# A graph layer on one core: the experts' bias sum as one bf16 product, and four key-value blocks taken from on-chip tiles

**Profiler page.** How to read it: one execution, slowest core, us unless ns; L and a number is a source line. 1 busy time by engine, 2 the same in 40 slices (tenths; PEclk the granted TensorE clock), 3 DMA queues, 4 the chain that set the end, 5 groups by cost and what they waited for, 6 DMA issues and landing times.

```text
span 2511.3 us, 46715 instructions
## 1 busy us (share of the span) xinstructions
PE 2388.7 (95%) x14755; PEld 2021.9 (81%) x14756; DVE 1749.6 (70%) x5958; ACT 1733.3 (69%) x5570; POOL 1701.5 (68%) x1782
## 2 busy tenths in 40 slices
PE   6589899999999999999999999999999999999997
PEld 6446688888888888888888888888888888888885
DVE  7344677777777777777777767777777677777753
ACT  4246577776777777777777677777776777777762
POOL 1276377777777777777777777777777777777600
PEclk9999999999999999999999999999999999999998
DMA  8885355555555555555555555555565555555500
GB/s 269 228 282 153 90 167 158 151 172 147 154 170 147 172 151 152 171 147 155 168 147 176 147 153 171 147 159 165 147 177 147 154 169 147 164 160 150 143 11 5
DMA packets 180708, 392.23 MB, mean 156 GB/s; under 512 B 57660, under 2 KB 116136, under 8 KB 173672
## 3 DMA queue, kind: packets, MB, share of 16 engines
q0 software_dynamic: 84880, 257.04, 36.4%
q1 hardware_dynamic: 87608, 117.31, 15.2%
q10 hardware_dynamic: 7968, 14.83, 2.0%
HBM read 367.65 MB, written 21.39 MB: 155 GB/s over the span
## 4 chain that ended last, share of the span: by engine, by line
PE 78%; DVE 16%; issue 3%; DMA 2%; ACT 1%; SPq 0%; DVEq 0%; ACTq 0%
PE bank_agg L912 18%; PE bank_d L1026 11%; PE bank_agg L933 8%; PE bank_d L999 7%; PE bank_d L1006 7%; PE bank_d L933 6%; PE bank_extra L1026 3%; PE bank_d L856 3%; DVE ln_small L1406 3%; PE bank_scores L866 2%; PE bank_d L968 2%; DVE ln_small L1407 2%; PE bank_d L988 2%; DVE ln_small L1395 2%; PE bank_d L975 1%
## 5 line engine op out<-in xcount | busy, mean ns | idle before, releaser
L608 POOL DMA_INDIRECT gathered_rows<-node_table,src_idx x1764 | 1693.1, 960 | 607.5 <-issue 561.9
L912 PE MATMUL bank_agg<-gathered_rows,weights 128*128 128x258 f32 x3528 | 830.4, 385 | 2.9 <-ACT weights L704 2.9
L912 PEld LDWEIGHTS bank_agg<-gathered_rows,weights 128*128 128x128 f32 x3528 | 653.8, 191 | 90.1 <-ACT weights L704 3.7
L715 ACT ACTIVATE far_mask<-iota_b,dst_local_negated 128x128 bf16<-128x128 bf16 x1764 | 540.1, 395 | 23.2 <-DVE dst_local_negated L1255 18.6
L704 ACT ACTIVATE weights<-far_mask,exp_bias 128x128 f32<-128x128 bf16 x1764 | 539.3, 390 | 2.9 <-PE bank_agg L912 2.9
L733 ACT ACTIVATE xn_t<-bank_d 128x256 f32<-128x256 f32 x147 | 56.5, 384 | 378.9 <-PE bank_d L954 378.9
L1026 PE MATMUL bank_d<-xn_t,w_expert 128*128 128x128 f32 x2352 | 288.7, 280 | 0.0
L1026 PEld LDWEIGHTS bank_d<-xn_t,w_expert 128*128 128x128 f32 x2352 | 271.6, 193 | 1.2
L999 PE MATMUL bank_d<-xn_t,w_ff 128*128 128x128 f32 x1568 | 189.3, 279 | 0.9 <-ACT xn_t L733 0.9
L933 PE MATMUL bank_d<-w_expert,h_ff 128*128 128x256 f32 x784 | 190.1, 385 | 0.0
L1276 DVE TENSOR_REDUCE scores<-score_products 128x6 f32<-128x450 f32 x294 | 182.9, 622 | 10.1
(11 more groups left out here) (232 smaller groups left out, 3116.4 us busy)
## 6 DMA issues: line engine op xcount, KB each, us to landing
onehot_t<-dst_row SPq DMA_DIRECT2D x49, 1152.0 KB, 7.5
gathered_rows<-node_table,src_idx POOLq DMA_INDIRECT x1764, 2.8
own_rows<-node_table SPq DMA_DIRECT2D x49, 128.5 KB, 8.1
block_x<-xn_turned SPq DMA_DIRECT2D x49, 128.0 KB, 2.4
xn_t_loaded<-xn_turned SPq DMA_DIRECT2D x49, 128.0 KB, 2.8
block_x<-in_xpad SPq DMA_DIRECT2D x49, 128.0 KB
block_x<-node_table SPq DMA_DIRECT2D x49, 128.0 KB
out<-result SPq DMA_DIRECT2D x49, 128.0 KB
```

Source lines behind the costliest of these rows:

```text
L608: nc.gpsimd.indirect_dma_start(out=rows[:, par, j, :], out_offset=None, in_=table, in_offset=bass.IndirectOffsetOnAxis(ap=src_i[:, place, ...
L715: ins = nc.scalar.activation(farm[:, j, :], iota_b[:, :], ACT.Abs, bias=ndl[:, j:j + 1])
L912: ins = pe.matmul(b_a[:, 0:n], wgt[:, j % (RING * PT), :], rows[:, par, j, 0:n], start=(j == 0), stop=(j == CH - 1))
```

**Starting point.**

- time, median of 3 runs: 2514.99 us (2513.03 to 2516.1)
- profiled execution: 2513.15 us, span 2511.3 us, granted clock 0.99
- TensorE matmul busy: 2388.7 us (95%)
- TensorE weight load busy: 2021.9 us (81%)
- VectorE busy: 1749.6 us (70%)
- ScalarE busy: 1733.3 us (69%)
- GpSimd busy: 1701.5 us (68%)
- chain that ended last: TensorE 78%, VectorE 16%, issue 3%, DMA 2%, ScalarE 1%

**Reference program.**

```python
xn = _layernorm(x)
x = x + gnn(xn, src, dst) + mix(xn)          # mix: linear attention, then feed-forward
x = x + moe(_layernorm(x))

# linear attention: every query needs the sums over all nodes
kv    = einsum('blhd,blhe->bhde', k_phi, v)
k_sum = k_phi.sum(axis=1)

# mixture of experts
probs = softmax(tokens @ router_w.T); rw, re = top_k(probs, 2); rw = rw / rw.sum()
combine = zeros((N, 8)).at[arange(N)[:, None], re].set(rw)
for e in range(8):
    h = gelu(tokens @ w1[e] + b1[e])
    y = h @ w2[e] + b2[e]
    out = out + combine[:, e:e+1] * y
```

**Modification.** The expert biases and the combine weights are each written as three bf16 parts, and the part products go into one bf16 product over 96 rows. VectorE splits the weights in each block (stage cp), and the biases once, ahead of `kv_blocks`. The stages cT and cb2 move: cT from behind y0 to behind h3, cb2 to behind y1; `cp` is new. The key-value steps begin with blocks 44 to 47, which still lie in the on-chip places, so that the first four loads fall away, and the first four steps wait for the last turned pair instead. The block ranges (`control`) are kept for 64 places instead of 128; that part of the diff, the new signals, the memsets and the bf16 identity are left out here.

```diff
+KV_ORDER = list(range(44, 48)) + list(range(44)) + [NB - 1]
...
 ORDER = """q br w0 y2 s2 qphi e0 w1 y3 s3 e1 att a0 e2 e3 k0 e4 f0 w2 k1 a1 attT a2 o w3 k2 w4 w5 f1 a3 a4 x1T k3
-           w6 k4 f1a f1b e5 f2a f2 ob f2b n2 n3 a5 a6 a7 k5 f3 a8 w7 w8 xmT g1 lg mg h0 h1 h2 rt g2 mh f4 nx y0 cT
-           f5 g3 s0 h3 cb2 y1 s1 g4""".split()
+           w6 k4 f1a f1b e5 f2a f2 ob f2b n2 n3 a5 a6 a7 k5 f3 a8 w7 w8 xmT g1 lg mg h0 h1 h2 rt cp g2 mh f4 nx y0
+           f5 g3 s0 h3 cT y1 cb2 s1 g4""".split()
...
-        s_eb2 = sb("b_expert2", [EXP, D])
+        s_eb2 = sb("b_expert2", [CB, D])
+        s_b2p = sb("b_expert2_parts", [CB, D], BF16)
+        cparts = sb("combine_parts", [P, CB], BF16)
+        identb = sb("ident_b", [P, P], BF16)
...
-        ct = sb("combine_t", [EXP, P])
+        ct = sb("combine_t", [CB, P], BF16)
...
+        ct_ps = b_c[0:CB, 256:512].bitcast(BF16)[:, 0:P]
...
             def load_turned(i):
-                sp.dma_start(kv_xt[i % 4], turned[i]).then_inc(f_xl[i % 4], 16)
+                sp.dma_start(kv_xt[i % 4], turned[KV_ORDER[i]]).then_inc(f_xl[i % 4], 16)
...
             for i in range(4):
                 sp.wait_ge(f_xs[i], 16 * len(range(i, len(PAIRS), 4)))
-            for i in range(4):
-                load_turned(i)
...
-                          (s_e1, ew1), (s_e2, ew2), (s_eb2, eb2)))
+                          (s_e1, ew1), (s_e2, ew2),
+                          *((s_eb2[32 * i + EXP * j:32 * i + EXP * (j + 1), :], eb2) for i in range(3) for j in range(3))))
...
-                    "cT": lambda: evac(ct[:, :], b_c[0:EXP, 256:256 + P], d_ct, d_ctT),
+                    "cT": lambda: evac(ct[:, :], ct_ps, d_ct, d_ctT),
...
-                    pe.wait_ge(f_xl[i % 4], 16 * (i // 4 + 1))
+                    if i < 4:
+
+                        pe.wait_ge(f_xt[0], at(f_xt, len(PAIRS) - 1))
+                    else:
+                        pe.wait_ge(f_xl[i % 4], 16 * (i // 4))
...
                 def p_ct():
-                    pe.wait_ge(d_cb[0], at(d_cb, b))
+                    pe.wait_ge(d_cp[0], at(d_cp, b))
 
                     pe.wait_ge(d_eg[0], at(d_eg, b, 3))
-                    pe.transpose(b_c[0:EXP, 256:256 + P], rt[:, 1, :], identf[:, :]).then_inc(d_ct[0], 1)
+                    pe.transpose(ct_ps, cparts[:, :], identb[:, :]).then_inc(d_ct[0], 1)
 
                 def p_b2():
                     pe.wait_ge(d_ctT[0], at(d_ctT, b))
-                    pe.matmul(b_c[:, 0:D], ct[:, :], s_eb2[:, :], start=True, stop=True).then_inc(d_cb2[0], 1)
+                    pe.matmul(b_c[:, 0:D], ct[:, :], s_b2p[:, :], start=True, stop=True).then_inc(d_cb2[0], 1)
...
+            def split_b2():
+
+                dve.wait_ge(s_wload, 16 * 17)
+                _, _, link, close = chain_of(dve, b_chain, 0)
+                for i in range(3):
+                    r = slice(32 * i, 32 * i + 3 * EXP)
+                    for _ in range(i):
+                        link(v.tensor_copy(s_b2p[r, :], s_eb2[r, :]))
+                        link(v.tensor_tensor(s_eb2[r, :], s_eb2[r, :], s_b2p[r, :], ALU.subtract))
+                    link(v.tensor_copy(s_b2p[r, :], s_eb2[r, :]))
+                close()
+
             def kv_blocks():
+                split_b2()
                 dve.wait_ge(f_acc[0], at(f_acc, NB - 1))
...
+                def combine_parts():
+                    part = [cparts[:, 0:CB].rearrange("p (i r) -> p i r", i=3)[:, :, EXP * a:EXP * (a + 1)] for a in range(3)]
+                    over = lambda t: t.unsqueeze(1).broadcast_to([P, 3, EXP])
+                    dve.wait_ge(d_cb[0], at(d_cb, b))
+                    link(v.tensor_copy(part[0], over(rt[:, 1, :])))
+                    link(v.tensor_tensor(rt[:, 2, :], rt[:, 1, :], part[0][:, 0, :], ALU.subtract))
+                    link(v.tensor_copy(part[1], over(rt[:, 2, :])))
+                    link(v.tensor_tensor(rt[:, 2, :], rt[:, 2, :], part[1][:, 0, :], ALU.subtract))
+                    v.tensor_copy(part[2], over(rt[:, 2, :])).then_inc(d_cp[0], 1)
```

More of the change, by code:

```diff
@@ L28 @@
 GT = 6
+BLK = 64
 NG = CH // GT
@@ L42 @@
 EXP = 8
+CB = 96
 EPS = 1e-5
-D_CHAIN = 57
+D_CHAIN = 61
 M_CHAIN = 9
@@ L135, in graph_block @@
         tile_rng = nc.dram_tensor("tile_range", (2, NT), F32).ap()
-        blk_rng = nc.dram_tensor("block_range", (3, P), I32).ap()
+        blk_rng = nc.dram_tensor("block_range", (3, BLK), I32).ap()
         rows = sb("gathered_rows", [P, 2, CH, ROW])
@@ L181, in graph_block @@
         zero = acc[:, 0:2 * (P + 1)]
-        ctl = sb("control", [1, 3 * P], I32)
+        ctl = sb("control", [1, 3 * BLK], I32)
         cols = sb("range_cols", [P, 12])
@@ L349, in graph_block @@
                                           ("xm_transposed", 1), ("xm_t_ready", 1))]
-        d_lg, d_nm, d_re, d_cb, d_ct, d_ctT, d_cb2 = [
-            sig("d_" + n) for n in ("logits_ready", "logit_max_ready", "router_exp_ready", "combine_ready",
+        d_lg, d_nm, d_re, d_cb, d_cp, d_ct, d_ctT, d_cb2 = [
+            sig("d_" + n) for n in ("logits_ready", "logit_max_ready", "router_exp_ready", "combine_ready", "combine_parts_ready",
                                     "combine_transposed", "combine_t_ready", "combine_b2_ready")]
@@ L355, in graph_block @@
         d_chain = sig("d_dve_chain", D_CHAIN)
+        b_chain = sig("b2_split_chain", 9)
         l_chain = sig("late_experts_chain", 2)
@@ L391, in further_chunks @@
                 with eng.Fori(0, NB) as b:
-                    more = eng.value_load(ctl[0:1, bass.ds(b + P, 1)], min_val=0, max_val=NT // CH)
+                    more = eng.value_load(ctl[0:1, bass.ds(b + BLK, 1)], min_val=0, max_val=NT // CH)
                     with eng.If(more > 0):
@@ L516, in further @@
             def further(k, b, c):
-                load_edges(tile_at(b + 2 * P, c * CH), 2, V)
-                spread_dst(b + 2 * P, c * CH, 0, 2, V)
+                load_edges(tile_at(b + 2 * BLK, c * CH), 2, V)
+                spread_dst(b + 2 * BLK, c * CH, 0, 2, V)
                 sp.dma_start(kcur[:, 0, :], knode[:, bass.ds(b, 1), :].rearrange("p b k -> p (b k)")).then_inc(V["key"][2], 16)
@@ L593, in _ @@
             pool.wait_ge(s_blk, 1)
-            pool.dma_start(blk_rng[0], coli[:, 0]).then_inc(s_blk_w, 16)
-            pool.dma_start(blk_rng[1], coli[:, 1]).then_inc(s_blk_w, 16)
-            pool.dma_start(blk_rng[2], coli[:, 2]).then_inc(s_blk_w, 16)
+            pool.dma_start(blk_rng[0], coli[0:BLK, 0]).then_inc(s_blk_w, 16)
+            pool.dma_start(blk_rng[1], coli[0:BLK, 1]).then_inc(s_blk_w, 16)
+            pool.dma_start(blk_rng[2], coli[0:BLK, 2]).then_inc(s_blk_w, 16)
             pool.wait_ge(s_blk_w, 48)
@@ L958, in p_q @@
                     if b == 0:
-                        pe.wait_ge(s_wload, 16 * 9)
+                        pe.wait_ge(s_wload, 16 * 17)
                         pe.wait_ge(s_kvm, 1)
@@ L1089, in _ @@
             v.memset(kself[:, :], 0.0)
+            v.memset(cparts[:, :], 0.0)
+            v.memset(s_b2p[:, :], 0.0)
             v.memset(carry[:, :, :], -BIG)
@@ L1121, in _ @@
             v.tensor_scalar(iota_b[:, :], i_up[:, 0:P], -1.0, None, ALU.add)
+            v.tensor_copy(identb[:, :], identf[:, :])
             v.tensor_scalar(iota8[:, :], i_up[:, 0:EXP], -1.0, None, ALU.add)
@@ L1524, in dense_parts @@
                 parts.update({"qphi": q_phi, "att": attention, "o": norm_1, "ob": beside_ff, "n2": norm_2, "n3": norm_3, "nx": add_normed, "lg": logits,
-                              "rt": router, "cb2": add_b2})
+                              "rt": router, "cp": combine_parts, "cb2": add_b2})
                 return parts
```

**Predicted.** TensorE, with next to no idle time in a steady step, was taken to bound the kernel: 2515 + 63 (47 steps) + 2 (last blocks) - 4 (start) + 2 (bias split) = 2578 us, lowered to 2574, range 2550 to 2588.

**Effect.** Run time went up by 4.3%.

With the change the kernel takes 2621.03 us (2619.5 to 2622.65, 4 runs) against 2514.01 us for the kernel before, run beside it: a ratio of 1.043, 95% interval 1.0416 to 1.0443. The direction was forecast; the time lies 33 us above the top of the range.

The account below looks back on a forecast made before the run.

Parts of the forecast that it names:

- TensorE has next to no idle time, so each wait lengthens the step: In a steady step, whatever makes TensorE wait lengthens the step; y2 1.35 us later, +63 us over 47 steps, saving included.
- The copy lands behind gelu, load and exp, and TensorE idles 1.4 us: ScalarE's copy lands near 1457.75, TensorE is free at 1456.35; VectorE then ends y1's products at 1459.7 instead of 1458.31.
- Nothing more than the wait is lost: In the steady steps the sum counted only y2's 1.35 us later start: +63 us over 47 steps, saving included.
- The cheaper product saves about 0.5 us of TensorE in each block: Bias product 0.15 us instead of 0.62, cheaper turn: some 25 us over 49 blocks; about 2488 us if the copy is ready.
- The key-value part takes 4 us off: At the start, where TensorE idled 17.20 us for turned blocks, the first four need no load: 4 us off.
- the split of the biases gives 2 back: Before the key-value sum is used, splitting the bias in nine chained VectorE operations costs about 2 us.
- The last blocks add 2 us: Behind the 47 steps counted, the last blocks add 2 us to the time.
- Part of the wait may be absorbed: For the whole kernel, part of the wait may be absorbed, so 2574 us was said instead of the sum of 2578.

**Why the prediction was right in its direction and too low in its size.**

The main cause of the outcome is the new place of the combine weights' copy on ScalarE. It stands behind the last gelu, a table load of 1.28 us and a warming exp of 0.20 us, and TensorE, which otherwise waits only 0.5 us in a steady step, waits 1.38 us for it in every block; with that idle time its clock falls to the lower level in more than half of the steps. The move alone, with the fp32 product left as it was, took the kernel to 1.0461 of its time; with the move undone and everything else of the change kept it was 0.9981.

- *TensorE has next to no idle time, so each wait lengthens the step.* Right. Short steps went from 45.53 to 46.86 us, +1.33 us; the prediction had +1.35. (Its own figures, 1459.72 for the new end of s1 less 1458.31 for the old, give 1.41, and it does not say where the 1458.1 in them comes from.)
- *The copy lands behind gelu, load and exp, and TensorE idles 1.4 us; y2 then starts 1.35 us later because VectorE adds the bias sum before y1's products.* Right: waits of 1.38 and 0.53 us in the trace. With the load and the exp moved behind the copy, and nothing else changed, the wait was gone and the kernel took 2506.77 us instead of 2621.03. The Trainium skill, ScalarE: Activation LUTs, section "What ACT_TABLE_LOAD costs", gives about 1283 ns for the load, and the trace agrees (1.28 us). The section adds about 1380 ns of drain to each switch, and there the trace does not agree: the exp starts 1.30 us after the load did.
- *Nothing more than the wait is lost.* This is the step that failed. The sum had no term for TensorE's clock: after the idle stretch, y2's eight matmuls ran at a granted clock of 0.50, the 1.2 GHz level, and took 3.4 to 3.65 us instead of 1.97 in 26 of the 46 steady steps. That is 43 us, beside 61 us for the waits less the saving, and with it the time leaves the range. With the wait filled by products whose result nobody reads, the bias product came no earlier, the clock stayed at 1.00, and the kernel took 2577.45 us, within 4 us of the 2574 predicted. The Trainium skill, TensorE: Matmul & The Clock Gate, section "A second HAM failure mode: psum-queue depth-cycling", describes for another kernel that short idle stretches between groups of matmuls make the clock swing between its two levels. The trace agrees, with 26 falls to 0.50 in 46 steps. Which of the steps are hit is not explained here.
- *The cheaper product saves about 0.5 us of TensorE in each block, 25 us, and if the copy is ready when y1 ends the time is 2488 us.* The saving is real and was 0.7 us, but the 2488 was wrong. With the table load and the exp behind the copy, the copy was ready in time, and the kernel took 2506.77 us: y2's wait of 0.53 us for VectorE stayed and took most of the saving, 45.35 us a step. With the order put back that wait was gone too and the first steady steps took 44.81 us, but then the gathers of GpSimd, 36 a block at 1.27 us each and without a pause, held the step at 45.7 us; the kernel took 2507.18 us. GpSimd had next to nothing to spare in the kernel before, 45.5 us of gathers to a step of 45.5. Only TensorE had been looked at.
- *The key-value part takes 4 us off, the split of the biases gives 2 back.* The trace of the changed kernel has less: its last key-value sum starts 2.8 us earlier, at 265.64 instead of 268.46 us, and its steady part begins 0.7 us earlier, which leaves 2.1 us for the split. But the starts of single executions differ by some us anyway. Alone, the key-value part measured 0.9998, 0.9988 to 1.0007, no difference that the times resolve: the idle time went from the wait for blocks to the wait for keys.
- *The last blocks add 2 us.* From the last mark to the end it was 5.7 us more, with the lower clock in it; the term was 3.7 us too small.
- *Part of the wait may be absorbed.* It was not. The central 2574 us was set 4 us under the sum for that, and that lowering went the wrong way.

**What to carry to other kernels.**

When an engine that sets the pace is made to wait for another one, look up what stands ahead of the awaited instruction in that other engine's own order, table loads above all, and take a copy that somebody waits for ahead of work that nobody does. Price such a wait on TensorE twice: the idle time, and the matmuls behind it at half the clock; here the first was 1.91 us a step in 46 steps, 88 us, of which the cheaper product hid a third, and the second 43 us. And before counting a saving on the busiest engine, divide every other engine's uninterrupted stream by the blocks: a second engine at the same pace limits what the saving is worth.

**What the runs showed of the hardware.**

- TensorE's clock fell behind idle stretches of 1.38 and 0.53 us with 1.55 us of work between them (1513.27 to 1514.82 us in the changed kernel), but not in every step: 26 of 46. In the kernel with the order alone moved it fell in 24 of 46, behind the stretch of 1.38 us and before a second one. Idle stretches of 0.5 us alone, two a step with the table load moved away, did not bring it down.
- Filling 1.5 us of each block on TensorE with useless products made the kernel 44 us faster than leaving it idle, 2577.45 against 2621.03 us.
- GpSimd's gathers of 128 rows each mostly started every 1.25 us (0.95 us busy, 0.30 us between them), now and then one of 1.1 to 1.3 us busy. In 500 us there were 396 in the kernel before, 395 with the order put back and 397 with the table load moved; in the changed kernel, where the first gathers of a block waited for TensorE (11 times, 26.3 us), there were 378.
